# Two-layer attention and feed-forward kernel: the first v product in another bank, bfloat16 parts on VectorE, jobs in other steps

### Which function is being tuned?

```python
# x: (8, 512, 128); layer 0: 16 heads, differential attention (two maps per head, 4 dims each)
xn = layernorm(x)
q, k, v = split(xn @ W_qkv)                 # 2 x 16 maps of 4 dims; v: 16 heads of 8
o = softmax(q1 k1' / 2) v - lam * softmax(q2 k2' / 2) v
o = rms_norm(o) * subln_w * (1 - LAMBDA_INIT)
x = x + o @ W_proj + b_proj + fp6_quantised(xn) @ fp6_quantised(weight).T + bias
# layer 1: 16 heads of 8 dims, rotary
xn = layernorm(x)
x = x + softmax(rope(q) rope(k)' / sqrt(8)) v @ w_proj + ffn(xn)   # 128 -> 512 -> 512 -> 128, +-1 weights, relu
```

### What does the change do?

- The first v product (`v0`, sequence 0) is one job of four tiles in the values' bank `ps_pv` and waits for the split of the first q there; the job after it no longer waits for it in the spare bank.
- VectorE makes the second and third bfloat16 parts itself, right behind the remainder; GpSimd's function for it is gone.
- Three more feed-forward jobs are in `DIRECT`.
- Many jobs stand one or a few steps earlier or later, or in another order in their step. The k product of sequence 2 stands a step later. In the last part `v0_a` of sequence 7 stands in step 9 and the rest of it in step 13 (both were in 12), and `exact1` of sequence 7 in step 6 (was 8).

```diff
@@ -73,7 +73,7 @@
 HALVES = ("q0_a", "k0_a", "v0_a", "q1_a", "k1_a", "v1_a", "quant_mm_a", "project0_a", "project1_a")
 PE_ONLY = ("ff1", "ff2", *HALVES)
 
-DIRECT = (("ff0", 1, 0), ("ff0", 2, 0), ("ff0", 3, 0), ("ff0", 4, 0), ("ff0", 5, 0), ("ff0", 6, 1), ("ff1_b", 6, 3), ("ff1_b", 7, 1), ("ff1_b", 7, 3))
+DIRECT = (("ff0", 1, 0), ("ff0", 2, 0), ("ff0", 3, 0), ("ff0", 4, 0), ("ff0", 5, 0), ("ff0", 5, 1), ("ff0", 6, 1), ("ff1_b", 0, 1), ("ff1_b", 7, 0), ("ff1_b", 7, 1), ("ff1_b", 7, 3))
 
 PROLOGUE = [*(("norm0", 0, part) for part in range(5)), ("fast_cols", 0), ("x_t0", 0), ("bound0", 0),
             ("fast", 0, "q", 0), ("fast", 0, "k", 0), ("fast", 0, "q", 1), ("q0", 0), ("k0", 0), ("exact0", 0)]
@@ -82,99 +82,101 @@
...
-OWN_BANK = {("fast", 0, "q", 0): 4, ("fast", 0, "k", 0): 2, ("fast", 0, "q", 1): 5, ("q0", 0): None}
+OWN_BANK = {("fast", 0, "q", 0): 4, ("fast", 0, "k", 0): 2, ("fast", 0, "q", 1): 5, ("q0", 0): None, ("v0", 0): None}
...
-    {0: [("v0_a", 0), ("v0", 0)], 1: [("fast", 0, "k", 1)], 2: [("setup", 0)], 5: [("quant", 0, 0), ("quant", 0, 1)],
-     6: [("quant", 0, 2), ("quant", 0, 3), ("quant", 0, 4)], 8: [("take", 0, "A", 0)], 10: [("quant", 0, 5), ("quant", 0, 6)],
-     12: [("quant_w", 0), ("norm0", 1, 0)], 13: [("w_t", 0), ("norm0", 1, 1), ("norm0", 1, 2)], 14: [("quant_mm_a", 0),
-     ("quant_mm", 0)], 15: [("norm0", 1, 3)]},
-    {0: [("norm0", 1, 4), ("regroup", 0, "A", 0)], 1: [("take", 0, "A", 1), ("x_t0", 1), ("regroup", 0, "A", 1), ("bias", 0)],
...
+    {0: [("v0", 0)], 1: [("fast", 0, "k", 1)], 2: [("setup", 0)], 5: [("quant", 0, 0), ("quant", 0, 1)], 6: [("quant", 0, 2),
+     ("quant", 0, 3), ("quant", 0, 4)], 9: [("quant", 0, 5)], 10: [("take", 0, "A", 0), ("quant", 0, 6)], 12: [("quant_w", 0),
+     ("norm0", 1, 0)], 13: [("w_t", 0), ("norm0", 1, 1), ("norm0", 1, 2)], 14: [("quant_mm_a", 0), ("quant_mm", 0)],
+     15: [("regroup", 0, "A", 0)]},
+    {0: [("norm0", 1, 3), ("norm0", 1, 4)], 1: [("take", 0, "A", 1), ("x_t0", 1), ("regroup", 0, "A", 1), ("bias", 0)],
...
-    {0: [("ff0", -1, 0), ("take", -2, "C", 1)], 1: [("ff0", -1, 1)], 2: [("q1_a", -1), ("regroup", -2, "C", 1), ("q1", -1)],
-     4: [("k1_a", -1), ("rope", -1, "q", 0), ("out_t1", -2), ("rope", -1, "q", 1)], 5: [("k1", -1)], 7: [("rope", -1, "k", 0),
-     ("rope", -1, "k", 1), ("ff0", -1, 2)], 8: [("v1_a", -1), ("take", 0, "A", 0), ("v1", -1)], 9: [("regroup", 0, "A", 0)],
-     10: [("qk_norm1", -1)], 11: [("ff0", -1, 3)], 12: [("project1_a", -2), ("project1", -2), ("norm0", 1, 0),
-     ("norm0", 1, 1)], 13: [("ff1", -1, 0, 0), ("ff1", -1, 0, 1), ("ff1", -1, 0, 2), ("ff1_b", -1, 0), ("norm0", 1, 2)],
-     14: [("exact1", -1), ("norm0", 1, 3), ("ff1", -1, 1, 0)], 15: [("ff1", -1, 1, 1), ("ff1", -1, 1, 2), ("ff1_b", -1, 1)]},
-    {0: [("ff1", -1, 2, 0), ("ff1", -1, 2, 1), ("take", 0, "A", 1)], 1: [("ff1", -1, 2, 2), ("norm0", 1, 4),
-     ("ff1_b", -1, 2)], 2: [("x_t0", 1)], 3: [("regroup", 0, "A", 1)], 4: [("quant", 1, 0), ("q0_a", 1), ("q0", 1)],
-     5: [("quant", 1, 1)], 6: [("ff1", -1, 3, 0), ("ff1", -1, 3, 1), ("quant", 1, 2)], 7: [("quant", 1, 3), ("quant", 1, 4),
-     ("ff1", -1, 3, 2), ("ff1_b", -1, 3)], 8: [("k0_a", 1)], 9: [("take", 0, "B", 0), ("k0", 1)], 10: [("quant", 1, 5),
-     ("quant", 1, 6)], 12: [("bias", 1)], 13: [("quant_mm_a", 1), ("quant_mm", 1)], 14: [("exact0", 1)], 15: [("ff2", -1, 0),
-     ("regroup", 0, "B", 0), ("take", 0, "B", 1), ("regroup", 0, "B", 1)]},
-    {1: [("combine", 0, 0), ("ff2", -1, 1)], 2: [("combine", 0, 1), ("combine", 0, 2)], 3: [("ff2", -1, 2), ("ff2_b", -1)],
-     4: [("combine", 0, 3), ("v0_a", 1)], 5: [("v0", 1)], 6: [("combine", 0, 4)], 7: [("ff_t", -1), ("combine", 0, 5),
-     ("out_t0", 0)], 9: [("take", -1, "C", 0), ("project0_a", 0), ("project0", 0)], 10: [("norm1", 0, 0)],
-     12: [("norm1", 0, 1), ("norm1", 0, 2)], 13: [("norm1", 0, 3), ("norm1", 0, 4)], 14: [("x_t1", 0)],
-     15: [("regroup", -1, "C", 0)]},
...
+    {0: [("ff0", -1, 0), ("take", -2, "C", 1)], 1: [("ff0", -1, 1), ("regroup", -2, "C", 1)], 2: [("q1_a", -1), ("q1", -1)],
+     4: [("rope", -1, "q", 0), ("out_t1", -2), ("k1_a", -1), ("rope", -1, "q", 1)], 5: [("k1", -1)],
+     6: [("rope", -1, "k", 0)], 7: [("rope", -1, "k", 1), ("ff0", -1, 2)], 8: [("v1_a", -1), ("take", 0, "A", 0)],
+     9: [("v1", -1), ("regroup", 0, "A", 0)], 10: [("qk_norm1", -1)], 11: [("ff0", -1, 3)], 12: [("project1_a", -2),
+     ("project1", -2), ("norm0", 1, 0)], 13: [("ff1", -1, 0, 0), ("ff1", -1, 0, 1), ("ff1", -1, 0, 2), ("norm0", 1, 1),
+     ("ff1_b", -1, 0), ("norm0", 1, 2)], 14: [("exact1", -1), ("ff1", -1, 1, 0), ("norm0", 1, 3)], 15: [("ff1", -1, 1, 1),
+     ("ff1", -1, 1, 2), ("ff1_b", -1, 1)]},
+    {0: [("ff1", -1, 2, 0), ("ff1", -1, 2, 1), ("norm0", 1, 4)], 1: [("ff1", -1, 2, 2), ("take", 0, "A", 1),
+     ("ff1_b", -1, 2)], 2: [("x_t0", 1)], 3: [("quant", 1, 0), ("q0_a", 1)], 4: [("regroup", 0, "A", 1), ("q0", 1)],
+     5: [("quant", 1, 1)], 6: [("quant", 1, 2), ("ff1", -1, 3, 0), ("ff1", -1, 3, 1)], 7: [("quant", 1, 3), ("ff1", -1, 3, 2),
+     ("ff1_b", -1, 3)], 8: [("quant", 1, 4), ("k0_a", 1)], 9: [("take", 0, "B", 0), ("k0", 1)], 10: [("quant", 1, 5),
+     ("quant", 1, 6)], 11: [("bias", 1)], 12: [("exact0", 1)], 13: [("quant_mm_a", 1)], 14: [("quant_mm", 1)],
+     15: [("ff2", -1, 0)]},
+    {0: [("regroup", 0, "B", 0), ("take", 0, "B", 1), ("regroup", 0, "B", 1), ("combine", 0, 0)], 1: [("ff2", -1, 1),
+     ("combine", 0, 1)], 2: [("combine", 0, 2)], 3: [("ff2", -1, 2), ("ff2_b", -1)], 4: [("v0_a", 1)], 5: [("v0", 1),
+     ("combine", 0, 3)], 7: [("combine", 0, 4), ("ff_t", -1), ("combine", 0, 5)], 8: [("out_t0", 0)],
+     9: [("take", -1, "C", 0), ("regroup", -1, "C", 0), ("project0_a", 0), ("project0", 0)], 10: [("norm1", 0, 0)],
...
-     8: [("bias", 7)], 9: [("exact0", 7), ("quant", 7, 6)], 12: [("v0_a", 7), ("v0", 7), ("regroup", 6, "B", 0),
-     ("ff2", 5, 0), ("ff2", 5, 1)], 13: [("ff2", 5, 2)], 14: [("ff2_b", 5)], 15: [("ff_t", 5)]},
...
+     ("quant", 7, 5)], 6: [("k0_a", 7)], 7: [("k0", 7), ("take", 6, "B", 0)], 8: [("bias", 7)], 9: [("exact0", 7),
+     ("quant", 7, 6), ("v0_a", 7)], 12: [("regroup", 6, "B", 0)], 13: [("v0", 7), ("ff2", 5, 0), ("ff2", 5, 1)],
+     14: [("ff2", 5, 2), ("ff2_b", 5)], 15: [("ff_t", 5)]},
...
-    {1: [("v1_a", 7)], 2: [("v1", 7)], 3: [("regroup", 5, "C", 1), ("out_t1", 5), ("qk_norm1", 7)], 5: [("project1_a", 5),
-     ("project1", 5)], 6: [("ff0", 7, 1)], 7: [("ff0", 7, 2)], 8: [("exact1", 7), ("ff0", 7, 3)], 9: [("take", 6, "C", 0),
-     ("ff1", 7, 0, 0), ("ff1", 7, 0, 1), ("ff1", 7, 0, 2), ("ff1_b", 7, 0)], 11: [("ff1", 7, 1, 0)], 13: [("ff1", 7, 1, 1)],
-     14: [("regroup", 6, "C", 0), ("ff1", 7, 1, 2)], 15: [("ff1_b", 7, 1), ("take", 6, "C", 1), ("regroup", 6, "C", 1)]},
...
+    {1: [("v1_a", 7)], 2: [("v1", 7)], 3: [("regroup", 5, "C", 1), ("qk_norm1", 7)], 4: [("out_t1", 5)],
+     5: [("project1_a", 5), ("project1", 5)], 6: [("exact1", 7), ("ff0", 7, 1)], 7: [("ff0", 7, 2)], 8: [("ff0", 7, 3),
+     ("take", 6, "C", 0)], 9: [("ff1", 7, 0, 0), ("ff1", 7, 0, 1), ("ff1", 7, 0, 2), ("ff1_b", 7, 0)], 11: [("ff1", 7, 1, 0)],
+     13: [("ff1", 7, 1, 1)], 14: [("ff1", 7, 1, 2)]},
...
@@ -750,14 +752,6 @@
                 pool.wait_ge(xn_split, 2 * b + 1)
                 nc.gpsimd.tensor_tensor(xn_lo, xn_ts[1][:], xn_hi.bitcast(F32), ALU.subtract).then_inc(xn_split, 1)
 
-            def split_rest(b, i):
-
-                times = 2 * (b - 1) + i
-                pool.wait_ge(thirds_made, THIRD_OPS * (times + 1))
-                nc.gpsimd.tensor_copy(qk_thirds[:, i, 1], qk_rest[:]).then_inc(rest_split, 1)
-                pool.wait_ge(rest_split, THIRD_OPS * times + 1)
-                nc.gpsimd.tensor_tensor(qk_thirds[:, i, 2], qk_rest[:], qk_thirds[:, i, 1], ALU.subtract).then_inc(rest_split, 1)
-
             def store(b):
 
                 if b == NSEQ - 1:
@@ -780,9 +774,7 @@
 
             def run(items):
                 for name, b, *_ in items:
-                    if name in ("q0", "k0") and b > 0:
-                        split_rest(b, "qk".index(name[0]))
-                    elif name == "v_move":
+                    if name == "v_move":
                         move_values(b)
                     elif name == "x_t1":
                         split_xn(b)
@@ -925,6 +917,8 @@
                     ins = in_columns(ps[:, tokens], w, xn_t[:, tokens])
                 elif name in ("v0", "v1"):
                     after("x_t" + name[1], b)
+                    if item == ("v0", 0):
+                        pe.wait_ge(split_ops[0], SPLIT_OPS)
                     w = (w0_v if layer == 0 else w1_v)[:]
                     for t in tiles:
                         ins = in_columns(ps[:, t * P:(t + 1) * P], xn_t[:, t * P:(t + 1) * P], w)
@@ -1340,12 +1334,14 @@
                         if b > 1:
                             dve.wait_ge(thirds_written[i], THIRDS_WRITTEN * (b - 1))
```

(34 more changed lines are left out.)

### Where does the old version spend its time?

The page is one execution under the profiler, slowest core; times in us unless marked ns, Lnnn a source line. Parts: engine busy times, 40 slices in busy tenths (PEclk is TensorE's granted clock), DMA queues, the critical chain, the costliest instruction groups (busy, mean ns, idle before and its releaser), DMA issues.

```text
span 813.9 us, 18430 instructions
## 1 busy us (share of the span) xinstructions
PE 749.1 (92%) x6975; PEld 250.4 (31%) x6975; DVE 554.7 (68%) x1185; ACT 755.6 (93%) x847; POOL 64.1 (8%) x84
## 2 busy tenths in 40 slices
PE   8888889999999999999999999999998889999997
PEld 5122222342323223232332323232332223333332
DVE  7788786778784687757876677856877476377322
ACT  4899989999999999999999999999989899899986
POOL 4111110000020100201011010101001000000000
PEclk9899999999999999999999999999999999999999
DMA  3916435502256025440265212660353403302500
GB/s 110 196 31 157 97 99 145 128 2 78 79 121 155 14 79 136 107 110 14 92 152 135 53 53 85 144 163 1 106 130 90 120 1 128 82 1 88 133 14 14
DMA packets 46000, 74.12 MB, mean 91 GB/s; under 512 B 7360, under 2 KB 23360, under 8 KB 45776
## 3 DMA queue, kind: packets, MB, share of 16 engines
q1 hardware_dynamic: 44096, 67.31, 32.3%
q0 software_dynamic: 1744, 5.44, 2.2%
q10 hardware_dynamic: 64, 0.10, 0.0%
HBM read 36.84 MB, written 35.65 MB: 89 GB/s over the span
## 4 chain that ended last, share of the span: by engine, by line
PE 55%; ACT 25%; DVE 10%; issue 7%; DMA 2%; SPq 1%; DVEq 0%; ACTq 0%
ACT probs L858 24%; PE ps_pv L1044 23%; PE ps_s L1025 12%; PE ps_misc L883 8%; PE ps_misc L879 6%; PE ps_misc L884 5%; PE ps_misc L872 1%; SPq L576 1%; DMA k_c<-parts_dram 1%; DVE pv_sb L1607 1%; ACT ff_out L810 1%; DVE h_lo L1283 0%; DVE h_hi L1281 0%; DMA k_ab<-thirds_dram 0%; DVE tmp L1145 0%
## 5 line engine op out<-in xcount | busy, mean ns | idle before, releaser
L858 ACT ACTIVATE probs<-ps_s 128x1024 f32<-128x1024 f32 x768 | 723.0, 1062 | 27.8 <-PE ps_s L1025 26.2
L1044 PE MATMUL ps_pv<-probs,v_aug 128*32 128x512 f32 x3072 | 410.2, 606 | 6.3 <-DVE pv_sb L1607 5.6
L1025 PE MATMUL ps_s<-q_ab,k_ab 32*128 32x512 bf16 x896 | 88.4, 384 | 24.4 <-ACT probs L858 21.9
L1025 PE MATMUL ps_s<-q_c,k_c 32*128 32x512 f32 (+1 forms) x640 | 81.8, 500 | 16.6 <-ACT probs L858 16.1
L1044 PEld LDWEIGHTS ps_pv<-probs,v_aug 128*32 128x32 f32 x3072 | 61.2, 108 | 98.0 <-issue 81.6
L883 PE MATMUL ps_misc<-h_hi,k_w 128*128 128x512 f32 x192 | 87.9, 458 | 3.4 <-DVEq L1285 1.2
L884 PE MATMUL ps_misc<-h_lo,k_w 128*128 128x512 f32 x192 | 75.7, 394 | 0.0
L1607 DVE STREAM_TRANSPOSE pv_sb<-ps_pv 128x512 f32<-128x512 f32 x48 | 34.4, 717 | 56.8 <-PE ps_pv L1044 53.0
L883 PEld LDWEIGHTS ps_misc<-h_hi,k_w 128*128 128x128 f32 x192 | 35.8, 187 | 105.5 <-issue 56.2
L1025 PEld LDWEIGHTS ps_s<-q_ab,k_ab 32*128 32x128 bf16 x896 | 22.6, 91 | 144.5 <-ACT probs L858 117.3
L1025 PEld LDWEIGHTS ps_s<-q_c,k_c 32*128 32x128 f32 (+1 forms) x640 | 30.9, 182 | 109.4 <-ACT probs L858 89.5
(11 more groups left out here) (168 smaller groups left out, 619.9 us busy)
## 6 DMA issues: line engine op xcount, KB each, us to landing
parts_dram<-qk_parts SPq DMA_DIRECT2D x38, 256.0 KB, 3.0
parts_dram<-qk_parts SPq DMA_DIRECT2D x16, 512.0 KB, 2.8
q_c<-parts_dram SPq DMA_DIRECT2D x32, 256.0 KB, 5.0
k_c<-parts_dram SPq DMA_DIRECT2D x32, 256.0 KB, 7.1
thirds_dram<-qk_thirds SPq DMA_DIRECT2D x42, 192.0 KB, 2.7
q_ab<-thirds_dram SPq DMA_DIRECT2D x56, 128.0 KB, 3.2
k_ab<-thirds_dram SPq DMA_DIRECT2D x56, 128.0 KB, 3.6
thirds_dram<-qk_thirds SPq DMA_DIRECT2D x28, 128.0 KB, 2.7
```

The lines of the kernel that those rows point to most:

```text
L858: nc.scalar.activation(probs[:, U.slot(s), 2 * half:2 * half + 2], ps_s[:, 2 * pair:2 * pair + 2], ACT.Exp, bias=-SCALE[U.layer] * BOUND[U ...
L1025: ins = nc.tensor.matmul(ps_s[:, bank, :], k[row:row + n, slot, c * P:(c + 1) * P], q[row:row + n, slot, :], start=True, stop=True)
L1044: ins = nc.tensor.matmul(ps_pv[32 * j:32 * j + 32, :], v_aug[:, U.v, c, a:a + 32], probs[:, U.slot(s), j, :], start=c == 0 and not odd, st ...
```

### How long did it take before?

| what | value |
|---|---|
| time, median of 3 | 815.64 us (815.59 to 815.67) |
| the profiled execution: time, span | 815.69 us, 813.9 us |
| ScalarE busy, whole span; 200 to 500 us | 755.6 us (93%); 97% |
| TensorE busy, whole span; 200 to 500 us | 749.1 us (92%); 94% |
| VectorE busy, whole span; 200 to 500 us | 554.7 us (68%); 71% |
| GpSimd busy | 64.1 us (8%) |
| ScalarE's copy of a feed-forward job to `ff_out`, 55 of them | 634 ns each |
| VectorE's cast to `h_hi` from `ff_out`, and subtraction to `h_lo`, 128x512 | 427 ns, 692 ns |
| ScalarE's exponential of 128x1024, 768 of them | 1062 ns each, 723.0 us together |

### What happened to the run time?

About level: a run takes 0.48% less time than it did.

| kernel | median | executions | ratio to before, 95% interval |
|---|---|---|---|
| before | 815.62 us | 814.66 to 816.32, 6 runs | |
| changed | 811.77 us | 811.26 to 813.02, 6 runs | 0.9952 [0.9941, 0.9964] |

A forecast was written before the change was run, and what follows sets the result against it. ScalarE was taken to bound the kernel's body, TensorE close behind, with larger holes at the start and in the last third. Terms -1.0, -0.9, +0.8, -1.2, -0.8 and -0.5 sum to -3.6 us: 812.0 us, range 809.2 to 815.6.

The forecast's parts named there:

- The first v product: At the start, no longer waiting for the split of k: about 1.0 us earlier, ScalarE's hole shrinking as much, -1.0 us.
- VectorE's extra work: Bfloat16 parts on VectorE, 14 times 1.12 us: jobs behind them that TensorE waits for may slip, +0.8 us.
- the strongest way to a slower kernel: VectorE delays the spare bank's release; TensorE loses 0.3 us at 14 places, 4.2 us: 816.2 to 817 us; slower 0.15.
- The earlier load before sequence 7: Before sequence 7's first unit, parts ready some 0.9 us earlier: -0.9 of ScalarE's 1.34 us idle.
- Three more direct feed-forward jobs: Feed-forward: 0.634 us each off ScalarE, 1.9 us, but the bank is held longer on VectorE: -1.2 us.
- The v product of sequence 7 in two halves: Last v0 split in two at other steps: halves the 2.07 us hole at 632 us, -0.8 us.
- The last maximum check two steps earlier: Near 772 us, removes the late load that costs ScalarE 0.67 us: -0.5 us.
- The other moved steps: All remaining jobs moved to other steps: no effect, left at zero.

### Why was the prediction right in its total, and which of its terms were wrong?

The predicted 812.0 us met 811.77 us, and the direction was right. The main cause of the gain is not one on which the sum rested: it is the jobs that stand in other steps of the table. About 2 of the 3.0 us gained at equal TensorE clock come from them, 0.7 to 1.2 us of it by the end of the first unit; the bank of the first v product gives 0.6 to 1.0 us, the bfloat16 parts on VectorE about 0.4 us, the list of direct jobs nothing. (The plain medians differ by 3.9 us; the rest is the clock of the executions and chance.) The 2 us are what remains when the parts that were run alone or undone are taken off, each of them uncertain by 0.3 to 0.5 us. Two traces with an undisturbed clock, of the old kernel with the new bank alone and of the changed kernel with the old list, give the same: they end 2.4 us apart, 0.4 of them by the bfloat16 parts. The moved jobs were not run alone.

- **The first v product, -1.0 us predicted.** In its own bank it need not wait for the split of k. Right in mechanism: the product started 0.88 us earlier, ScalarE's hole of 1.23 us went, and between traces at full clock with and without the wait the third step starts 1.0 us apart. Alone the bank gave 0.6 us at equal clock (813.96 us, ratio 0.9993 [0.9984, 1.0002], which just holds 1); with the product put back in the spare bank the changed kernel took 813.28 us, 1.0 us more at equal clock. The traces of before and after seemed to say 3 us, but the other 2 us were a stretch of low clock. It does not follow from the wait each time: of three executions with the old bank and an idle time of 1.53 or 1.54 us two had it and one had not. Of four with the new bank none had it, so the bank may make it rarer, which these few traces do not show.
- **VectorE's extra work, +0.8 us predicted as small slips in many places.** VectorE now makes the second and third bfloat16 parts of q and k. Its 14 times 1.12 us are there, but busy time rose from 554.7 to 556.5 us, not by 15.7, for GpSimd had been holding up VectorE's own instructions by nearly as much. With the parts alone on VectorE it was 556.7 us. The work that is left is paid at one place: TensorE's idle time at the third unit's first take of the values went from 1.60 to 2.35 us, +0.75. The size of that was right, the spread wrong, and the strongest way to a slower kernel (0.3 us lost at each of 14 places) did not occur. A cost that had no term is the clock: behind the hole of 2.35 us it fell in three of four traces, behind that of 1.60 us in none of three. With the parts alone the mean granted clock was 0.9928 against 0.9956, worth 1.2 us, and the kernel took 815.53 us, no less than before. The changed kernel as a whole had 0.9963, so in sum it does not pay this; with the v product put back it had 0.9941.
- **The earlier load before sequence 7, -0.9 us, since the parts are ready sooner.** Right: ScalarE's hole of 1.34 us went, and the parts alone gave 0.77 us there.
- **Three more direct feed-forward jobs, -1.2 us.** Wrong, and the largest term. The list has three jobs in and one out, so it saves two copies, not three, and ScalarE's 1.1 us of saved work bought nothing: with the old list of direct jobs the changed kernel took 811.52 us. A direct job holds the spare bank for two instructions of VectorE of 0.69 us where ScalarE's copy holds it for 0.6 us, which may be where the saving goes; no run shows that by itself.
- **The v product of sequence 7 in two halves, -0.8 us.** Mostly wrong. Its hole fell from 2.07 to 1.56 us, not to half, but one before a feed-forward copy in the same unit grew from 0.77 to 1.86 us; without the earlier load that unit gained 0.2 us. The grown hole comes with the moved jobs: it is 0.78 us with the bank alone and 0.77 us with the parts alone.
- **The last maximum check two steps earlier, -0.5 us.** Right: the load of k for the last unit was issued at 752.2 us instead of 761.8, the hole of 0.67 us before that unit went, and the unit before it gave 0.8 us, with the other jobs moved in it.
- **The other moved steps, left at zero without a reason.** The largest miss. With a quantisation part one step earlier and the take of the values later, TensorE's waits of 0.60 and 0.46 us at the end of the first unit went, -1.1 us (-0.7 and -1.2 in two other traces with the same first unit); the steps of the loop gave about 0.2 us for each sequence, 0.9 us from the 6th to the 18th unit; the third to fifth units gave back 0.55 us beside the parts' hole, the last unit 0.4 us.

So -1.2 and -0.8 were credited to terms that gave 0 and 0.2 us, and the moved jobs gave the 2 us that the sum did not have. The total was right by luck: two misses of opposite sign cancel.

### What carries over to other kernels?

Before a lead between two traces is put down to a change, compare their granted clock stretch by stretch, and find the same place in a run without the change: here 2 of 3 us at the start came with a low clock that one execution had and another, with the same wait, had not. Where GpSimd does elementwise work beside a busy VectorE, add the stretched VectorE instructions to its price; moving it over can leave VectorE's busy time nearly as it was, 554.7 and 556.7 us here. In a kernel whose engines take jobs in a fixed order, a list of "moved steps" deserves its own term: look in the trace for the waits behind each moved job, at the ends of units above all, and check whether a removed wait opens another further down the same chain.

### What did the runs show of the hardware that was not expected?

- **GpSimd stretches VectorE's instructions to its own end.** A 128x64 tensor-tensor instruction of 0.23 us took 1.08 us, one of 0.20 us took 0.51 us, both ending within 0.1 us of GpSimd's. With the bfloat16 parts alone moved to VectorE, 15.7 us of new instructions raised its busy time by 2.0 us, so about 14 us of it had been such stretching, for some 28 us of GpSimd work. A sum with one input in PSUM kept its 0.69 us in the middle of a GpSimd instruction.
- **The clock of the same kernel differs from execution to execution, and it explains most of the spread of the times.** The kernel before took 813.52 us at a mean granted clock of 0.999 and 817.07 us at 0.991; the fitted slope is 0.43 us for each 0.001. After nearly equal idle times of TensorE the clock fell in one execution and not in another: after 1.54 us it fell at 20.5 us in the kernel before, but after 1.53 us it did not in the changed kernel with the v product put back; around 2.35 us of idle time it fell at 102 us in the changed kernel, but not in the one with the old list of direct jobs. The Trainium skill ("TensorE: Matmul & The Clock Gate", section "What's actually happening") says that the activity monitor runs freely and does not restart with the kernel; by that rule, the traces agree: the first rise to full clock came at 6.8 us in the kernel before and at 6.2, 7.5, 7.0, 4.3, 4.7, 4.9 and 7.3 us in the others, though all warm up with the same 60 transposes.
- **A gap that is filled is not a gap that is free.** Twelve transposes in TensorE's idle time made the kernel 0.19% slower, 816.45 us; no run here shows why.
